# The third row group multiplied along with the first two for eight blocks, in a graph and expert kernel

**Profile.** How to read it: one execution, slowest core, us unless ns; L and a number is a source line. 1 busy time by engine, 2 the same in 40 slices (tenths; PEclk the granted TensorE clock), 3 DMA queues, 4 the chain that set the end, 5 groups by cost and what they waited for, 6 DMA issues and landing times.

```text
span 115.6 us, 2451 instructions; the slowest of 8 cores (112.4 to 115.6 us)
## 1 busy us (share of the span) xinstructions
PE 104.4 (90%) x767; PEld 95.1 (82%) x767; DVE 89.5 (77%) x171; ACT 61.5 (53%) x122; POOL 33.3 (29%) x54
## 2 busy tenths in 40 slices
PE   3969699696999999999979799999999999999980
PEld 1328799686999999999979699989898899888870
DVE  1468999698999576298799799689999891677882
ACT  4257999189999999793999502531440011101100
POOL 6345564247136058309042500005300200010000
PEclk9999999999999999999999999999999999999998
DMA  1999997738499999999500000000000002000101
GB/s 26 250 232 247 349 303 274 276 89 332 145 252 346 300 262 333 333 333 363 234 30 0 6 3 0 0 3 6 0 0 0 0 0 96 3 0 0 45 0 45
DMA packets 6109, 15.94 MB, mean 138 GB/s; under 512 B 1072, under 2 KB 1608, under 8 KB 6096
## 3 DMA queue, kind: packets, MB, share of 16 engines
q1 hardware_dynamic: 6096, 15.79, 44.2%
HBM read 15.26 MB, written 0.52 MB: 137 GB/s over the span
## 4 chain that ended last, share of the span: by engine, by line
PE 34%; ACT 20%; DMA 17%; issue 11%; POOL 7%; DVE 7%; ACTq 1%; DVEq 0%; SPq 0%; POOLq 0%
PE bank L1073 15%; DMA adj_in<-adj_shared 8%; ACT x_in L530 8%; DMA adj_in<-adj_late 6%; PE bank L994 5%; ACT adj_hi L521 5%; PE bank L996 5%; PE bank L995 5%; ACT xn_hi L532 4%; DMA x_in<-x_all 3%; POOL b_parts L467 2%; POOL agg_sum L481 1%; PE bank L998 1%; PE bank L999 1%; DVE stats L682 1%
## 5 line engine op out<-in xcount | busy, mean ns | idle before, releaser
L994 PE MATMUL bank<-xn_hi,adj_hi 128*128 128x258 f32 x128 | 37.0, 289 | 4.3 <-DVE xn_lo L687 4.3
L996 PE MATMUL bank<-xn_hi,adj_lo 128*128 128x258 f32 x128 | 36.1, 282 | 0.0
L995 PE MATMUL bank<-xn_lo,adj_hi 128*128 128x256 f32 x128 | 36.0, 281 | 0.0
L994 PEld LDWEIGHTS bank<-xn_hi,adj_hi 128*128 128x128 f32 x128 | 24.1, 189 | 5.6 <-issue 5.3
L998 PE MATMUL bank<-xn_hi,mask 128*128 128x258 f32 x96 | 27.1, 282 | 0.0
L999 PE MATMUL bank<-xn_lo,mask 128*128 128x256 f32 x96 | 27.0, 281 | 0.0
L995 PEld LDWEIGHTS bank<-xn_lo,adj_hi 128*128 128x128 f32 x128 | 24.2, 189 | 0.3
L996 PEld LDWEIGHTS bank<-xn_hi,adj_lo 128*128 128x128 f32 x128 | 24.2, 189 | 0.0
L521 ACT ACTIVATE adj_hi<-adj_in 128x1024 fp32r<-128x1024 f32 (+1 forms) x19 | 17.4, 918 | 11.4 <-DMA adj_in<-adj_shared 5.6
L701 DVE TENSOR_TENSOR adj_lo<-adj_in,adj_hi 128x1024 fp32r<-128x1024 f32 (+1 forms) x19 | 20.0, 1052 | 3.4 <-ACT adj_hi L521 3.4
L999 PEld LDWEIGHTS bank<-xn_lo,mask 128*128 128x128 f32 x96 | 18.1, 189 | 0.0
(11 more groups left out here) (98 smaller groups left out, 133.4 us busy)
## 6 DMA issues: line engine op xcount, KB each, us to landing
adj_in<-adj_late SPq DMA_DIRECT2D x8, 512.0 KB, 11.9
x_in<-x_all SPq DMA_DIRECT2D x5, 512.0 KB, 7.1
adj_in<-adj_shared SPq DMA_DIRECT2D x5, 512.0 KB, 8.4
x_in<-w_exp SPq DMA_DIRECT2D x4, 512.0 KB, 13.1
x_in<-x_all SPq DMA_DIRECT2D x6, 256.0 KB, 6.0
adj_in<-adj_shared SPq DMA_DIRECT2D x6, 256.0 KB, 7.5
x<-x_own SPq DMA_DIRECT2D x1, 512.0 KB, 10.7
out<-x SPq DMA_DIRECT2D x4, 128.0 KB, 2.2
```

The source lines that it names most:

```text
L994: nc.tensor.matmul(agg[g][:, 0:DX], a_hi, x_hi, start=start, stop=False)
L995: nc.tensor.matmul(agg[g][:, 0:D], a_hi, x_lo, start=False, stop=False)
L996: mm = nc.tensor.matmul(agg[g][:, 0:DX], a_lo, x_hi, start=False, stop=stop)
```

**Timings so far.**

- time, median of 3 runs: 116.86 us (116.09 to 116.96)
- the profiled execution: its own time: 117.15 us
- its span (slowest core; the others 112.4 to 115.6 us): 115.6 us
- TensorE products (PE), busy: 104.4 us, 90%
- VectorE (DVE), busy: 89.5 us, 77%
- ScalarE (ACT), busy: 61.5 us, 53%
- GpSimd (POOL), busy: 33.3 us, 29%
- granted TensorE clock, mean of the slowest core: 0.997

**Reference program.**

```python
def _L0_gnn_ref(cur, incidence_m):            # 4096 x 256, 4096 x 4096
    head = (incidence_m > 0).astype(incidence_m.dtype)
    head = head / jnp.maximum(jnp.sqrt(jnp.sum(head * head, axis=-1, keepdims=True)), EPS)
    inc = incidence_m + head
    return (inc @ cur) / jnp.sum(inc, axis=-1, keepdims=True)

def _L0_ffn_ref(x, W_gate, b_gate, W_thr, b_thr, W_exp, b_exp):   # 8 experts, 256 x 256
    adapted = softmax(x @ W_gate + b_gate) - sigmoid(x @ W_thr + b_thr) * 0.25
    weights = adapted * (adapted >= 0)
    weights = weights / where(sum(weights) == 0, 1, sum(weights))
    ex_out = jnp.einsum('td,edf->etf', x, W_exp) + b_exp[:, None, :]
    return jnp.einsum('etf,te->tf', ex_out, weights)

x = x + _L0_gnn_ref(_layernorm(x), adj)
x = x + _L0_ffn_ref(_layernorm(x), ...)
```

**Change tried.** The first four chunks (eight blocks) now carry the adjacency of groups 0, 1 and 2, and TensorE multiplies all three; group 2 keeps 24 late tiles in three pieces instead of 32 in four. The x chunks become eight of two blocks and four of four, in place of six and five. TensorE gets ticks of its own for the sign products, the spread of the inverse norms, the turn and the logits, while the other engines keep theirs. The first four experts of groups 0 and 1 stand together at tick 31 in four different banks, among them bank 7, so the bias products, which write bank 7 too, wait until expert 3 is combined. The data is laid out on the host to match.

```diff
-X_BLOCKS = [2] * 6 + [4] * 5
+X_BLOCKS = [2] * 8 + [4] * 4
 SHARED = 2
+EARLY_CHUNKS = 4
+EARLY_BLOCKS = sum(X_BLOCKS[:EARLY_CHUNKS])
 STEPS = []
 for n, blocks in enumerate(X_BLOCKS):
-    STEPS.append((sum(X_BLOCKS[:n]), blocks, tuple(range(SHARED))))
+    STEPS.append((sum(X_BLOCKS[:n]), blocks, tuple(range(SHARED + 1 if n < EARLY_CHUNKS else SHARED))))
 for g in range(SHARED, G):
-    STEPS += [(b, LATE_BLOCKS, (g,)) for b in range(0, J, LATE_BLOCKS)]
+    STEPS += [(b, LATE_BLOCKS, (g,)) for b in range(EARLY_BLOCKS if g == SHARED else 0, J, LATE_BLOCKS)]
...
-TILES = LATE * LATE_BLOCKS
+TILES = EARLY_BLOCKS + LATE * LATE_BLOCKS
...
-JOINED_STEP = X_CHUNKS + (JOINED - SHARED) * J // LATE_BLOCKS
+JOINED_STEP = len(STEPS) - J // LATE_BLOCKS
...
-EXPERTS_AT = (26, 29, 30, 35, 36, 44, 46, 47, 63, 65, 67, 70, 72, 73, 74, 74)
+SUM_SIGNS_AT = 21
+SPREAD_INVERSE_AT = 28
+TURN_ROWS_AT = (26, 48, 68)
+LOGITS_AT = (31, 53, 72)
+EXPERTS_AT = (31, 31, 31, 31, 35, 44, 46, 47, 63, 65, 67, 70, 72, 73, 74, 74)
...
-HIGH_AT = (-1, -1, 0, 10, 21, 29, 44, 46)
-LOW_AT = (-1, -1, 5, 5, 24, 31, 36, 47)
+HIGH_AT = (-1, -1, 0, 21, 29, 44, 46)
+LOW_AT = (-1, -1, 5, 24, 31, 36, 47)
...
-        FEW, MORE = (6, 2, 3), (4, 5, 6, 2, 3)
+        FIRST, MORE = (6, 2, 3, 7, 6, 2, 3, 6), (4, 5, 6, 2, 3)
...
-        ffn_bank = [FEW[n % len(FEW)] if n < MANY else MORE[(n - MANY) % len(MORE)] for n in range(len(EXPERTS))]
+        ffn_bank = [FIRST[n] if n < MANY else MORE[(n - MANY) % len(MORE)] for n in range(len(EXPERTS))]
...
             def load_x(k):
-                over = pairs_to_free(FIRST_UNIT[k + 1])
+                over = pairs_to_free(blocks_of(k).stop)
...
             def biases():
...
+                pe.wait_ge(combined, combined_by(3))
...
-                elif t < TILES:
-                    s = X_CHUNKS + t // LATE_BLOCKS
+                elif EARLY_BLOCKS <= t < TILES:
+                    s = X_CHUNKS + (t - EARLY_BLOCKS) // LATE_BLOCKS
...
-                if t == COUNT_JOINED_AT:
+                if t == SUM_SIGNS_AT:
                     count_signs()
-                if t == SPREAD_AT:
+                if t == SPREAD_INVERSE_AT:
                     spread()
                 for b in range(len(BATCHES)):
-                    if t == TURN_AT[b]:
+                    if t == TURN_ROWS_AT[b]:
                         turn(b)
-                    if t == GATE_AT[b]:
+                    if t == LOGITS_AT[b]:
                         gates(b)
```

More of the change, by code:

```diff
@@ L135, in build_program @@
     x_own = nc.dram_tensor("x_own", [P, G, D], F32, kind="ExternalInput").ap()
-    adj_shared = nc.dram_tensor("adj_shared", [N * UNIT], F32, kind="ExternalInput").ap()
+    adj_shared = nc.dram_tensor("adj_shared", [sum(SIZE[:X_CHUNKS]) * P], F32, kind="ExternalInput").ap()
     adj_late = nc.dram_tensor("adj_late", [LATE, P, STEP], F32, kind="ExternalInput").ap()
@@ L347, in x_landing, with one_piece @@
             return x_in[:, x_place(k)].rearrange("p (c e) -> p c e", e=D * ROW_PAIR)
-        def one_piece(t, k, width):
-            first, blocks, _ = STEPS[k]
-            return t[first * P * width:(first + blocks) * P * width].rearrange("(p e) -> p e", p=P)
+        def one_piece(t, sizes, k):
+            return t[sum(sizes[:k]) * P:sum(sizes[:k + 1]) * P].rearrange("(p e) -> p e", p=P)
         def row_pairs_of(k):
@@ L392, in load_x @@
             def load_x(k):
-                over = pairs_to_free(FIRST_UNIT[k + 1])
+                over = pairs_to_free(blocks_of(k).stop)
                 if over:
                     sp.wait_ge(xn_lo_ready, over)
-                sp.dma_start(x_landing(k), one_piece(x_all, k, D).rearrange("p (c e) -> p c e", e=D * ROW_PAIR)).then_inc(x_landed[k], 16)
+                sp.dma_start(x_landing(k), one_piece(x_all, [blocks * D for blocks in X_BLOCKS], k).rearrange("p (c e) -> p c e", e=D * ROW_PAIR)).then_inc(x_landed[k], 16)
             load_x(0)
@@ L401, in _ @@
                     load_x(k + 1)
-                load_adj(k, one_piece(adj_shared, k, UNIT))
+                load_adj(k, one_piece(adj_shared, SIZE, k))
                 if k == 0:
@@ L1139, in build_program, with in_pieces @@
     return nc
-def in_pieces(a, width):
-    return np.concatenate([np.ascontiguousarray(a[:, b * width:(b + n) * width]).ravel()
-                           for b, n, groups in STEPS if len(groups) == SHARED])
+def in_pieces(pieces):
+    return np.concatenate([np.ascontiguousarray(piece).ravel() for piece in pieces])
 def kernel(x, adj, L0_ffn_W_gate, L0_ffn_b_gate, L0_ffn_W_thr, L0_ffn_b_thr, L0_ffn_W_exp, L0_ffn_b_exp):
@@ L1153 @@
     x_all = x.reshape(P, J // ROW_PAIR, ROW_PAIR, D).transpose(0, 1, 3, 2)
-    x_all = in_pieces(x_all.reshape(P, J * D), D)
+    x_all = in_pieces(x_all.reshape(P, J, D)[:, first:first + blocks] for first, blocks, _ in STEPS[:X_CHUNKS])
     gate = np.concatenate([np.asarray(L0_ffn_W_gate), np.asarray(L0_ffn_W_thr)], axis=1)
@@ L1167 @@
         turned = adj[own].reshape(P, G, P, J).transpose(3, 2, 1, 0)
-        first = turned[:, :, :SHARED].transpose(1, 0, 2, 3)
-        late = turned[:, :, SHARED:].reshape(J // LATE_BLOCKS, LATE_BLOCKS, P, G - SHARED, P).transpose(3, 0, 2, 1, 4)
+        by_block = turned.transpose(1, 0, 2, 3)
+        pieces = [by_block[:, first:first + blocks, groups[0]:groups[-1] + 1] for first, blocks, groups in STEPS]
         maps.append(shared | {
             "x_own": np.ascontiguousarray(x[own].reshape(P, G, D)),
-            "adj_shared": in_pieces(first.reshape(P, J * UNIT), UNIT),
-            "adj_late": np.ascontiguousarray(late.reshape(LATE, P, STEP)),
+            "adj_shared": in_pieces(pieces[:X_CHUNKS]),
+            "adj_late": in_pieces(pieces[X_CHUNKS:]).reshape(LATE, P, STEP),
         })
```

**After the run.** The kernel now needs 1.9% more time.

The changed kernel is slower: 119.07 us (118.93 to 119.47) against 116.56 us, a ratio of 1.0189 with a 95% interval from 1.0139 to 1.0238. Run again later, beside the kernel before, it took 119.06 us against 116.96 us, 1.0185 (1.0113 to 1.0257). The profiled execution has a span of 117.4 us on its slowest core, core 4; before it was 115.6 us on core 3.

A forecast was written before the change was run, and what follows sets the result against it. The prediction took TensorE to bound the kernel once its stream has started. From 116.86 us it took 3.2 us of closed gaps, added 0.5 for a larger first piece and took 0.85 of waits: 113.3 us, range 111.8 to 115.5 us.

The forecast's parts named there:

- TensorE sets the end, so the change can only close or open gaps of TensorE: Whole kernel once TensorE's stream has started: TensorE, busy 21.00 of 21.00 us from 31 to 52 us, bounds the time.
- The gaps while x arrives, 3.2 us, are won, less 0.5 us for the larger first piece: TensorE gaps at 10 to 13 and 22 to 28 us close: 3.2 us gained, less 0.5 us.
- the 2.7 forecast: Shared phase, in which x arrives: net gain of 2.7 us, the 3.2 us of gaps less 0.5 us.
- 1.6 us was forecast: End of the shared phase: later by 4.3 − 2.7 = 1.6 us, from work moved ahead less the gain.
- Half of the 1.7 us of waits for the signs and the diagonal comes back: Between shared phase and joined tiles: of TensorE's waits, 0.8 us for signs and 0.9 for the inverse diagonal, 0.85 returns.
- The way to the other side: Joined tiles: VectorE's joins, each behind ScalarE's copy, come 4.5 us too late, giving 117.8 us; slower by over 1%: 0.05.
- −3.6 us forecast: Whole kernel: the terms − 3.2 + 0.5 − 0.85 us, from 116.86 to 113.3 us.

**Why the prediction was wrong.**

The main cause: 40 products, 4.7 us of TensorE's work at its pace of 178 products in 21.00 us, were moved from a place where they cost nothing to one where they cost. In the kernel before, the stretch from VectorE's first join to the bias products is paced by VectorE's list (19.8 us of it), and TensorE's tiles only fill it. With 40 products left out of the kernel before, behind the spread of the inverse norms, which starts that stretch, it took 116.97 us against 116.96 us. In the shared phase, in which x arrives, every product counts, less the gaps that it fills. And the gaps that the move opened behind the joins let TensorE's granted clock fall to half: of some 2.2 us of loss about 0.6 to 1.0 us is the later order, and about 1.3 us the clock.

Point by point, as medians of the cores of the profiled executions where nothing else is said:

- **TensorE sets the end, so the change can only close or open gaps of TensorE.** This premise is the step that failed. It was read from a busy share of 21.00 of 21.00 us from 31 to 52 us, and true for that phase. From the first join on, TensorE had no gap either, but only because it had just enough to do: the bias products started 0.6 us behind VectorE's end of the turned weights' split (87.55 + 0.42 us against 88.53 us, core 3), and with the 40 products left out they started 0.3 us earlier behind the first join (20.5 instead of 20.8 us, on the cores whose clock stayed up). Two engines were bound at once. Taking work from one of them opened gaps, 4.3 us from 76 to 91 us on the slowest core, and saved no time. From the first join to the last product the kernel took 44.55 us before and 44.7 us in the changed kernel.
- **The gaps while x arrives, 3.2 us, are won, less 0.5 us for the larger first piece.** This was near: the shared phase took 1.9 us longer with 4.7 us of products put in, so 2.8 us came back, and the first tile came 0.8 us later, which leaves 2.0 us of the 2.7 forecast. But the end of the phase, on which the counts, sums and signs hang, therefore moved back by 2.7 us, where 1.6 us was forecast, and I counted this as free, for a stretch behind it that would be shorter by all the work moved away.
- **Half of the 1.7 us of waits for the signs and the diagonal comes back.** Both waits vanished, and from the end of the shared phase to the first join it took 14.4 instead of 15.6 us. This 1.2 us is all that was won of the 4.7 us moved away. More was to be had: the spread stood 2.1 us behind the end of the diagonal that it reads (0.1 us before). With turn and spread two and three ticks earlier the stretch was 13.15 us in the trace; the time, 119.22 us, ratio 1.0165, does not tell it apart.
- **The way to the other side** that I named, joins too late for the joined tiles at 117.8 us, has the right engine and stretch, but no joined tile waited: the waits stood at the fifth expert (1.7 us) and at the bias products (2.1 us). It got too small a chance, because I compared the ticks and not the lengths of the two lists between spread and bias products. The ticks were miscounted by one as well: three tiles of group 2 stand behind the spread instead of twelve, not four instead of thirteen.

The sum of the rows: +2.7 − 1.2 + 0.2 = +1.7 us at the last product on the median core, where its clock doesn't fall, instead of the −3.6 us forecast.

On the slowest core it is less. The 3.2 us of gaps were read on core 3, the latest of the kernel before; over its eight cores they are 1.0 to 3.2 us, 1.9 us in the median, and in the changed kernel 0.0 us on every core (at most 0.5 us in its second profile). So the latest core won most: before, its shared phase ended at 51.8 us, 1.4 us behind the median, in the changed kernel at 53.6 us, 0.6 us behind it. Its last product ended at 112.2 us before. In the changed kernel the latest core whose clock didn't fall ended at 112.8 us, and core 4, whose clock fell, at 114.0 us.

The rest is the clock. In the profiled execution of the kernel before no core's granted clock falls below 0.99 in any stretch of 2 us from 6 to 110 us; in the changed one it fell to 0.50 behind the new gaps on four of eight cores (one of them harmlessly, ahead of another wait), and three of them took 46.2 us instead of 44.7 us from the first join to the last product. The time is that of the slowest core, and the 1.5 us falls on one of them in most executions: seven of the eight executions of the changed kernel, with a mean clock of 0.980 to 0.982 on the slowest core, took 118.93 to 119.47 us, and the one with 0.998 there took 117.78 us. With the gaps filled by products whose results are thrown away, it took 117.81 and 118.16 us where every clock stayed up, against 116.96 us for the kernel before on the same chip. With longer warm-up as well, it took 117.88, 118.13 and 118.56 us where every clock stayed up, against 117.56 us, and its ratio was 1.0105 (1.0035 to 1.0176) against the changed kernel's 1.0185 (1.0113 to 1.0257). These two intervals overlap, so the ratios alone do not show the clock's share; what shows it is that the executions part by the clock, 117.8 to 118.6 us with all clocks up and 119.4 to 119.6 us with one core's down. So I put 0.6 to 1.0 us of the loss on the later order and about 1.3 us on the clock. This split is an estimate from few executions, and the places of the stages are medians of single profiles.

One rival fell: that the single wait of 2.1 us at the bias products is the cause. With VectorE's split of the turned weights put earlier it was gone, the next expert waited 1.8 us for VectorE instead, and the kernel took 120.64 us. Another, the order of TensorE's ticks, was not parted from the clock: with all ticks put back the kernel took 119.90 us, ratio 1.0174, since the gap moved ahead of the signs (4.5 us on the slowest core) with the clock at 0.50 behind it. And one test stayed open: with 31 products, 3.7 us, left out of the shared phase of the changed kernel all stages came earlier as expected, the first join at 66.2 instead of 67.5 us, but the time, 119.14 us with an interval from 1.0092 to 1.0286, does not show it.

The Trainium skill, "PSUM — Partial Sum Buffer", section "Engine vs sequencer instructions", says that the queues of ScalarE, VectorE and GpSimd are strictly first in, first out. The trace agrees: VectorE keeps its order from the first join to the split of the turned weights, 19.8 and 20.1 us, and what TensorE waits for does not pass what stands ahead of it.

**What to carry to other kernels.**

A busy share of 100% does not say that an engine is the bound; ask of each stretch what the others' lists take between the same two hand-overs, and by how much the busy engine arrives behind them. Work moved out of such a stretch is worth only that margin (here 0.6 us by the trace, and 0.3 us when the work was left out), while it costs in full where it is put, less the gaps that it fills. Before such a change is built, leave the work out at its old place and time that: here it would have shown 0.0 us for 4.7 us of work. And where the slowest of several cores is the time, read a gap on all of them: the 3.2 us of the latest core were 1.9 us on the median one.

**What the runs showed of the hardware.**

I had not expected that gaps so short would bring TensorE's clock down, nor that it is uneven from core to core. It stood at 0.50 of full speed behind a wait of 1.7 us (after another of 0.5 us and few products between), behind one of 2.1 us and behind waits for the first x of 2.0 to 3.2 us, for 3 to 4 us and each time on some cores only: on others waits of 2.6 to 2.9 us for the first x left it at 1.00. With TensorE's ticks put back it fell on all eight cores, behind waits of 2.8 to 4.5 us for the signs. In the profiled execution of the kernel before, whose longest wait for x is 1.5 us, it never fell below 0.99 in a stretch of 2 us up to 110 us; but that kernel is not free of it, for in 6 of 38 other executions at least one of its cores shows a mean clock below 0.99, against all 8 of the changed kernel.

What a fall costs depends on what follows. One ahead of gapless work cost 1.5 us (46.2 against 44.7 us from the first join to the last product). One behind the 1.7 us wait in the changed kernel, with the wait at the bias products still ahead, cost nothing (44.7 us); with that wait filled by thrown-away products it cost 0.9 to 1.1 us. In the kernel before with 40 products left out, four cores had such a fall and took 44.9 to 45.1 us instead of 44.4 to 44.5, 0.5 to 0.7 us, at an unchanged time of the whole.

The Trainium skill, "TensorE: Matmul & The Clock Gate", Part 1, section "What's actually happening", gives the clock gate two states, 1.2 GHz for an idle engine and 2.4 GHz for a busy one. The trace agrees with the levels: stretches of 2 us that lie wholly within a fall show 0.50, which is the lower one, and the others 1.00 or a mean of both.
